# Epsilon of the logarithms as an immediate number in a two-layer graph network

### What is the reference?

```python
def layer_norm(h, g, b, eps=1e-05):
    mu = h.mean(-1, keepdims=True)
    var = ((h - mu) ** 2).mean(-1, keepdims=True)
    return (h - mu) / jnp.sqrt(var + eps) * g + b
...
s = jnp.sum(Kh[src] * Qh[dst] * Eh, axis=-1, keepdims=True) / np.sqrt(DH)
score = jnp.exp(jnp.clip(s, -5.0, 5.0))
wV = jax.ops.segment_sum(Vh[src] * score, dst, num_segments=n)
Z = jax.ops.segment_sum(score, dst, num_segments=n)
h_attn = (wV / (Z + 1e-06)).reshape(n, D)
h1 = layer_norm(h + (h_attn @ wo + bo), g1, be1)
ffn = jax.nn.relu(h1 @ w1 + b1) @ w2 + b2
h = layer_norm(h1 + ffn, g2, be2)
...
h = jnp.maximum(_layernorm(x, axis=-1), 0.0)
x = x + layers(h, edge_attr, edge_index)
```

### What was edited?

The bias of two logarithms, which pointed to a column `eps_col` of the tile `vec`, is given as the number `EPS` in the instruction. The column and the memset that filled it are gone, so the columns after it in `vec` move by one.

```diff
-        eps_col = col("eps")
...
-                act.activation(st[:, h, 2, 0:g], st[:, h, 1, 0:g], ACT.Ln, bias=eps_col, scale=1.0 / D).then_inc(lg.sem, 1)
+                act.activation(st[:, h, 2, 0:g], st[:, h, 1, 0:g], ACT.Ln, bias=EPS, scale=1.0 / D).then_inc(lg.sem, 1)
...
-                act.activation(LG1[:, :], psT[u.slot], ACT.Ln, bias=eps_col).then_inc(variance_logged.sem, 1)
+                act.activation(LG1[:, :], psT[u.slot], ACT.Ln, bias=EPS).then_inc(variance_logged.sem, 1)
...
-            dve.memset(eps_col, EPS)
```

### What did one profiled run look like?

The page is one execution under the profiler, slowest core; times in us unless marked ns, Lnnn a source line. Parts: engine busy times, 40 slices in busy tenths (PEclk is TensorE's granted clock), DMA queues, the critical chain, the costliest instruction groups (busy, mean ns, idle before and its releaser), DMA issues.

```text
span 3258.0 us, 44397 instructions
## 1 busy us (share of the span) xinstructions
PE 2518.7 (77%) x9768; PEld 1151.6 (35%) x9768; DVE 2330.4 (72%) x4108; ACT 2004.4 (62%) x3995; POOL 2113.5 (65%) x2219
## 2 busy tenths in 40 slices
PE   5999999978787659999998988772777770386653
PEld 2333333345433223333333753331333330263321
DVE  6888888779866437777776778763999990397552
ACT  3999999855455438777876545442888880374331
POOL 6777777045277767777772006776777777694776
PEclk9999999989799879999998989886999995698776
DMA  3444444255322136656554543322777772363321
GB/s 83 130 133 133 130 134 136 79 161 170 117 75 75 44 92 181 181 175 184 172 184 142 182 138 103 92 73 69 229 228 227 226 223 57 109 194 129 99 91 43
DMA packets 249563, 441.64 MB, mean 136 GB/s; under 512 B 53220, under 2 KB 59710, under 8 KB 249528
## 3 DMA queue, kind: packets, MB, share of 16 engines
q1 hardware_dynamic: 180712, 345.03, 32.7%
q0 software_dynamic: 68816, 96.24, 11.5%
HBM read 274.00 MB, written 169.78 MB: 136 GB/s over the span
## 4 chain that ended last, share of the span: by engine, by line
PE 43%; issue 19%; POOL 18%; DVE 9%; DMA 7%; POOLq 1%; ACT 1%; SPq 1%; DVEq 1%; ACTq 0%
POOL GB L616 10%; PE banks L1317 7%; PE banks L1325 7%; PE banks L1331 6%; PE banks L1340 6%; PE banks L1336 5%; PE banks L1293 5%; PE banks L1348 3%; POOL out_dram L641 2%; POOL x L641 2%; POOL normed L641 2%; DMA normed<-N,IB 2%; DMA out_dram<-OUT,IB 2%; DMA x<-OUT,IB 1%; DVE PAY L1210 1%
## 5 line engine op out<-in xcount | busy, mean ns | idle before, releaser
L1293 PE MATMUL banks<-ident,N 128*128 128x128 f32 x2076 | 320.8, 285 | 322.8 <-POOL N L666 152.3
L616 POOL DMA_INDIRECT GB<-normed,IB x400 | 403.2, 1008 | 134.6 <-issue 113.3
L616 POOL DMA_INDIRECT GB<-in_x_dram,IB x400 | 399.7, 999 | 134.7 <-issue 112.1
L616 POOL DMA_INDIRECT GB<-x,IB x400 | 389.8, 974 | 134.7 <-issue 113.0
L1293 PEld LDWEIGHTS banks<-ident,N 128*128 128x128 f32 x2076 | 244.7, 144 | 626.5 <-issue 444.3
L727 ACT ACTIVATE SQ<-banks,vec 128x512 f32<-128x512 f32 x369 | 251.9, 683 | 332.9 <-PE banks L1320 215.8
L1325 PE MATMUL banks<-SQ,mean 128*128 128x512 f32 x738 | 423.9, 657 | 10.2 <-ACT SQ L727 10.0
L1317 PE MATMUL banks<-HT,center 128*128 128x512 f32 x492 | 292.9, 679 | 151.0 <-DVE HT L1041 144.4
L739 ACT ACTIVATE HID<-banks,vec 128x512 f32<-128x512 f32 x492 | 310.3, 681 | 55.0 <-PE banks L1331 54.8
L1074 DVE TENSOR_TENSOR N<-banks,st 128x512 f32<-128x512 f32 x246 | 169.8, 690 | 214.2 <-ACT st L723 214.2
L1009 DVE TENSOR_REDUCE st<-X 128x8 f32<-128x512 f32 (+1 forms) x246 | 192.9, 784 | 156.1 <-POOLq L346 116.6
(11 more groups left out here) (160 smaller groups left out, 4821.8 us busy)
## 6 DMA issues: line engine op xcount, KB each, us to landing
X<-in_x_dram SPq DMA_DIRECT2D x194, 256.0 KB
X<-x SPq DMA_DIRECT2D x194, 256.0 KB
ends<-GB POOLq DMA_DIRECT2D x75, 512.0 KB
X<-ends SPq DMA_DIRECT2D x50, 512.0 KB
normed<-N SPq DMA_DIRECT2D x97, 256.0 KB
N<-normed SPq DMA_DIRECT2D x97, 256.0 KB
x<-OUT SPq DMA_DIRECT2D x97, 256.0 KB
out_dram<-OUT SPq DMA_DIRECT2D x97, 256.0 KB
```

The lines of the kernel that those rows point to most:

```text
L616: pool.indirect_dma_start(out=GB[:, h, g, :], out_offset=None, in_=table[l][:, :], in_offset=bass.IndirectOffsetOnAxis(ap=IB[:, h, g:g + 1 ...
L1293: ins = pe.transpose(to[:, 128 * j:128 * j + 128], rows[:, h, g0 + 2 * j:g0 + 2 * j + 2, :].rearrange("p g d -> p (g d)"), ident[:, :])
```

### How long did it take before?

| what | value |
|---|---|
| median of 3 runs | 3261.78 us (3254.39 to 3265.95) |
| span of the profiled execution, its own time in the trace | 3258.0 us |
| busy: PE / DVE / ACT / POOL | 2518.7 / 2330.4 / 2004.4 / 2113.5 us |
| mean granted TensorE clock | 0.911 of full |
| gathers L616 by table, 400 each: input / normed / x | 999 / 1008 / 974 ns mean |
| dense stages, about | 40 to 655, 1175 to 1765, 2255 to 2765 us |

### Faster or slower?

The kernel now needs 1.1% more time.

The changed kernel takes 3293.74 us (3292.62 to 3294.48, 4 runs) against 3260.91 us for the kernel before in the same comparison, a ratio of 1.0106 (95% interval 1.0093 to 1.0120). It is slower by 33 us, where no change was forecast.

What follows compares the result with a forecast made beforehand. The prediction took matmuls to bound the first two dense stages, GpSimd's gathers and scatters the last dense and first fix stages, and VectorE the edge stages. It summed 3261.8 - 4 = 3258 us, within 3246 to 3268.

Steps and rivals of the forecast that it cites:

- the chain runs over VectorE: Edge stages: VectorE was said to set the pace, so savings there would count only in filling and draining.
- The price of the column: ScalarE's logarithms: 492 small at 88 ns and 369 wide at 82 ns, some 73 us of ScalarE's 2004.
- the saved time became waiting: First dense stage: ScalarE already waits for matmuls, so it would wait 258 ns longer per unit.
- The gain outside the last edge stage: Filling and draining of nine stages, a few fix-stage units: nine times some three units at 170 ns, about 4 us.
- The slower way that was named: Last layer: earlier row loads slow 400 gathers from 974 to 1008 ns, adding 13.6 us, about 3275 us; slower 0.07.

### Why was the prediction wrong?

The forecast was 3258 us, with no change likeliest; the kernel takes 3293.74 us, slower by 1.06%.

**The main cause.** In the last edge stage GpSimd's product N (the centred rows times their reciprocal root, 1,024 columns, 1.90 us alone) and VectorE's scan S (running sums over the edges, 520 columns, 1.24 us alone) exclude each other: whoever starts second waits for the other's end. Both hang on the same reduction of VectorE by arms of about 1 us: two more VectorE instructions lead to the scan, ScalarE's small logarithm and exponential to the product. Before the change the scan won, in most periods by 0.04 to 0.06 us. The logarithm became 0.09 us shorter, so the product won by about as much, and 21 of 25 scans took 2.95 us. GpSimd had time to lose in this stage, busy for 110 of 136 us with its waits counted, and VectorE, busy for 126, had little. The scans lost 36 us there; less the 3 us that the kernel was ahead when the stage began, this is the 33 us. With the immediate number in the 25 logarithms of this stage alone the kernel took 3298.49 us against 3262.6, the whole loss; with the number everywhere but there it took 3259.68. A copy of 0.19 us put ahead of the product in the changed kernel brought it back to 3260.15 us.

**The step that failed** is the one that put the edge stages at nothing, beyond their filling and draining, with the words "the chain runs over VectorE". The reading was right: VectorE sets the pace there. The conclusion was not: it took an earlier result of ScalarE, off that chain, as harmless. The result was an earlier start of GpSimd's product, and the product makes VectorE wait without any semaphore between the two: 21 scans at 2.95 us in place of 1.24, some 36 us. What the two engines share is not shown by a run here. The Trainium skill states a rule that fits on its page "SBUF — State Buffer", section "SBUF: two separate sides": the port pair that VectorE and GpSimd share is an exclusive lock, taken by whichever starts first for its whole instruction, also when a VectorE instruction with two inputs in SBUF meets a GpSimd one that reads SBUF. The traces agree in the order, and in the size to within 0.2 us: a full wait would make the second of the two 3.10 us long in either order, and it took 2.90 us (the product) and 2.96 (the scan).

**The profile before had shown it.** VectorE's small update of PAY, the messages that the scan sums, comes just ahead of the scan. It takes a third of a microsecond in the second edge stage, where GpSimd has no product to make, and five times that in the first. VectorE by shape, 670 to 870 us and then 1780 to 1930 us, kernel before:
```profile
L1210 DVE SCALAR_TENSOR_TENSOR PAY<-S,CB,PAY 128x68 f32<-128x68 f32 x25 | 41.7, 1669 | 0.0
```
```profile
L1210 DVE SCALAR_TENSOR_TENSOR PAY<-S,CB,PAY 128x68 f32<-128x68 f32 x25 | 8.5, 339 | 0.0
```
And the product N of GpSimd by line, first edge stage and then last, kernel before (duration ns min/median/max):
```profile
L666 POOL TENSOR_TENSOR N<-XM,st x25: 1899/1901/1902, 669.7 to 849.4; 128x1024 f32<-128x1024 f32 x25
```
```profile
L666 POOL TENSOR_TENSOR N<-XM,st x24: 1900/2886/2899, 2819.8 to 2946.6; 128x1024 f32<-128x1024 f32 x24
```
Such a pair of durations for one instruction of one shape is the sign of a wait that the views of waits do not name. The short durations within a stage fit too: the last three updates of the first edge stage, with no product beside them, took a third of a microsecond, and the first three products of the last, with no scan beside them, 1.90 or 1.91 us. In the first edge stage the product already came first, by about 0.2 us, and VectorE paid; in the last it came second. The order there was a matter of 0.04 us, less than the change moved.

**What held.** The price of the column, read from instructions of the same shape that name no column, was put at 82 ns on the wide logarithm and 88 on the small one; it measured 90 and 91. In the matmul-bound dense stages the saved time became waiting.

**What came near by luck.** The gain outside the last edge stage was forecast at about 4 us, from the filling and draining of nine stages (its own terms, 27 units at 170 ns, give 4.6). The changed kernel was 3.0 us ahead when the last edge stage began. But 1.7 us of this came from the middle of the first edge stage, from its first scan to its last: 172.7 us in place of 174.4, and 172.6 to 172.7 in the three other kernels that have the number in that stage's logarithms. There the product already came first, so an earlier start of it shortened VectorE's wait. The small update of PAY after the change, 670 to 870 us:
```profile
L1208 DVE SCALAR_TENSOR_TENSOR PAY<-S,CB,PAY 128x68 f32<-128x68 f32 x25 | 39.3, 1573 | 0.0
```
The same 90 ns thus gained in one edge stage and lost in another, by the order that they met. Over the whole kernel the gain is at the edge of what can be told from none: the kernel with the number everywhere but in the last edge stage took 0.9990 (0.9981 to 1.0000) of the time before.

**The slower way that was named** was the wrong one: longer gathers in the last layer, 13.6 us. They took 974 ns as before. The chance of slower was put at 0.07, and the range, 3246 to 3268 us, left no room for an order that turns.

### What carries over to other kernels?

Where VectorE and GpSimd work in the same stage, compare the durations of one instruction across stages and units: two durations for one shape can be the mark of an exclusion between engines, and the starts tell who pays. Before making a third engine faster, follow what it releases, and see whether it moves GpSimd's start across that of a VectorE instruction; a lead of 40 ns is not safe against a change of 90. If the engine with the work to spare has come first, a little delay on it can be worth more than the speed-up that turned the order: here 0.19 us of added copying per unit took back 33 us. The same wait still stands in the first edge stage of both kernels, where VectorE's update of PAY took 41.7 us in all before the change, against 8.5 in the second edge stage, without a product; no run moved the product there, so what that would bring is not shown.

### What did the runs show of the hardware?

The exclusion is whole, not a sharing of rate: with the product ahead it kept its 1.90 us, while the scan's 1.24 became 2.95. The second instruction ends a little sooner than a start at the other's end would give: by 0.20 us for the product, by 0.14 for the scan. It goes by instruction: split in two halves, the product let the scan in between them (scan 2.09 us), and the second half waited in its turn (1.97 us from its start, 1.04 with no scan beside it). It does not hold for every pair: VectorE's reduction of X, with one input, took 1.21 us while the product was under way and 1.20 with only two small copies on GpSimd. The time of waiting is counted as busy in the records of both engines, so VectorE's busy time rose with its loss. The immediate number saves about 90 ns an instruction on ScalarE, at 8 columns (91) as at 512 (90).
